# Row sums of phase 1's softmax split over VectorE, GpSimd and TensorE, with the squares moved to GpSimd

### Which function is being tuned?

```python
h = (x - mean) * rsqrt(var + 1e-5) * gamma + beta           # x: 4 x 4096 x 1024, f32
q, k, v = split(h @ w_qkv + b_qkv)                           # 16 heads of 64
attn = softmax(q @ k.T / 8)                                  # rows of 4096 keys
x = layernorm(x + (x + (attn @ v) @ w_out + b_out))
s = x @ Win + bin_                                           # 64 wide
g = einsum('btmh,mh->btm', relu(s[..., None] * W1 + b1), W2) + b2
out = layernorm(x + g @ Wout + bout)
```

### What was edited?

Z of a run in phase 1: VectorE adds 12 key blocks (11 adds), GpSimd adds 8 others (7 adds) into a second buffer, VectorE joins the two at step 13, and TensorE sums blocks 20 to 31 in one burst of 24 matmuls at the end of the run and folds the joined buffer in. GpSimd also takes over the squares of Q and K. Side units are at most 256 columns wide and stand 15 to a run in place of 14. The accumulators are single, no longer alternating by run.

```diff
-OWN_SUMS = (range(6, 16), range(22, 32))
-ADDED = (0, 1, 2, 3, 4, 5, 16, 17, 18, 19, 20, 21)
-
-
-ADD_AT = {1: 1, 2: 2, 3: 3, 4: 4, 5: 5, 9: 6, 10: 7, 11: 8, 12: 9, 13: 10, 14: 11}
+OWN_SUMS = range(20, 32)
+ADDED = (0, 2, 4, 5, 7, 9, 10, 12, 14, 15, 17, 19)
+POOLED = (1, 3, 6, 8, 11, 13, 16, 18)
+ADD_AT = {n: n for n in range(1, len(ADDED))}
+JOIN_AT = 13
...
-    CUTS["V", p] = chain_cuts([256, 256, 384, 256, 256, 384, 256] * 2 if p < NPAIR - 1 else
-                              [256] * 16)
+    CUTS["V", p] = chain_cuts([256] * 15 + [128] * 2)
...
-        order += q + k[:2] + b[:1] + k[2:10] + b[1:2] + k[10:] + v[:2] + b[2:3] + v[2:3] + b[3:] + v[3:]
-    return {8 * (i // 7) + 1 + i % 7: u for i, u in enumerate(order)}
+        order += (q + k[:6] + b[:1] + k[6:13] + b[1:2] + k[13:] + v[:5] + b[2:3]
+                  + v[5:8] + b[3:] + v[8:])
+    return {RUN * (i // 15) + 1 + i % 15: u for i, u in enumerate(order)}
...
+def pooled(it):
+
+    return (len(POOLED) - 1) * (it + 1)
...
-        return ("Z", (D - 8) // RUN, (D - 8) % RUN // 8) if D and D % 8 == 0 else None
+        return ("Z", D // RUN - 1, 0) if D and D % RUN == 0 else None
...
-ADDED_FREED = {NKT * it + ADDED[n] + 16: added(it - 1) + n + 2
-              for it in range(SHARED) for n in (0, 3, 6, 9)}
+ADDED_FREED, POOLED_FREED = {}, {}
+for it in range(SHARED):
+    for n in (3, 7, 11):
+        if n < len(ADDED):
+            ADDED_FREED[NKT * it + ADDED[n - 3] + 16] = added(it - 1) + n
+    for n in (1, 4, 7):
+        POOLED_FREED[NKT * it + POOLED[max(n - 2, 0)] + 16] = pooled(it - 1) + n
+
+
+
+SQUARED = {"Q7": 0, "K7": 1, "K15": 2}
...
-                    for m in range(1, NPAIR - 1):
-                        g.wait_ge(v_m, MISC["V", m, len(CUTS["V", m]) - 1] + 1)
-                        if m + 2 < NPAIR:
-                            weights(m + 2)
-                        if m < 6:
-                            spill(m)
+                    def squares(p, ci):
+
+                        kb, qb = kv_buf(p), (p % 2) * 1536
+                        if ci == 0:
+                            g.wait_ge(v_m, MISC["Q", p, 7] + 1)
+                            qs = qT_sb[:, qb:qb + 1536]
+                            g.tensor_tensor(sq_sb[:, 0:1536], qs, qs, op=ALU.mult)
+                            dst, src = sq_sb[:, 1536:2048], q_of(p, 3)
+                        else:
+                            g.wait_ge(v_m, MISC["K", p, 8 * ci - 1] + 1)
+                            g.wait_ge(t_m, MISC["B", p, ci - 1] + 1)
+                            dst = sq_sb[:]
+                            src = kT_sb[:, kb + 2048 * (ci - 1):kb + 2048 * ci]
+                        g.tensor_tensor(dst, src, src, op=ALU.mult).then_inc(g_sq)
+
+                    def accumulate(it, n):
+
+                        i, done = NKT * it + POOLED[n], pooled(it - 1) + n - 1
+                        acc = added_sums(1)
+                        g.wait_ge(a_exp, i + 1)
+                        if n == 1:
+                            if it >= 1:
+                                g.wait_ge(v_acc, added(it - 1))
+                            g.tensor_tensor(acc, exps(NKT * it + POOLED[0]), exps(i),
+                                            op=ALU.add).then_inc(g_acc)
+                        else:
+                            g.wait_ge(g_acc, done)
+                            g.tensor_tensor(acc, acc, exps(i), op=ALU.add).then_inc(g_acc)
+
+                    for D in range(BUSY):
+                        it = D // RUN
+                        for n in range(1, len(POOLED)):
+                            if POOLED[n] // 2 + 1 == D % RUN:
+                                accumulate(it, n)
+                        if D in UNITS and UNITS[D][0] + str(UNITS[D][2]) in SQUARED:
+                            squares(UNITS[D][1], SQUARED[UNITS[D][0] + str(UNITS[D][2])])
+                        if it and it % 3 == 0 and D % RUN == 3:
+                            m = it // 3
+                            g.wait_ge(v_m, MISC["V", m, len(CUTS["V", m]) - 1] + 1)
+                            if m + 2 < NPAIR:
+                                weights(m + 2)
+                            if m < 6:
+                                spill(m)
...
-                            if n in (7, 15):
-                                squares(p, (n + 1) // 8)
...
                         i, done = NKT * it + ADDED[n], added(it - 1) + n - 1
+                        acc = added_sums(0)
                         v.wait_ge(a_exp, i + 1)
                         if n == 1:
-                            if it >= 2:
-                                v.wait_ge(t_m, MISC["Z", it - 2, 1] + 1)
-                            v.tensor_tensor(added_sums(it), exps(i - 1), exps(i),
+                            if it >= 1:
+                                v.wait_ge(t_m, MISC["Z", it - 1, 0] + 1)
+                            v.tensor_tensor(acc, exps(NKT * it + ADDED[0]), exps(i),
                                             op=ALU.add).then_inc(v_acc)
                         else:
                             v.wait_ge(v_acc, done)
-                            v.tensor_tensor(added_sums(it), added_sums(it), exps(i),
-                                            op=ALU.add).then_inc(v_acc)
+                            v.tensor_tensor(acc, acc, exps(i), op=ALU.add).then_inc(v_acc)
+
+                    def add_pooled(it):
+
+                        v.wait_ge(g_acc, pooled(it))
+                        v.wait_ge(v_acc, added(it) - 1)
+                        v.tensor_tensor(added_sums(0), added_sums(0), added_sums(1),
+                                        op=ALU.add).then_inc(v_acc)
...
+                        if D < BUSY and D % RUN == JOIN_AT:
+                            add_pooled(D // RUN)
...
+                        if i in POOLED_FREED:
+                            s.wait_ge(g_acc, POOLED_FREED[i])
...
-                            t.wait_ge(v_sq, 3 * p + ci + 3)
+                            t.wait_ge(g_sq, 3 * p + ci - 2)
...
-                        more = it < SHARED and n == 1
+                        more = it < SHARED
```

More of the change, by code:

```diff
@@ L99, in side_units @@
         b = [("B", p, n) for n in range(4)]
-        order += q + k[:2] + b[:1] + k[2:10] + b[1:2] + k[10:] + v[:2] + b[2:3] + v[2:3] + b[3:] + v[3:]
-    return {8 * (i // 7) + 1 + i % 7: u for i, u in enumerate(order)}
+        order += (q + k[:6] + b[:1] + k[6:13] + b[1:2] + k[13:] + v[:5] + b[2:3]
+                  + v[5:8] + b[3:] + v[8:])
+    return {RUN * (i // 15) + 1 + i % 15: u for i, u in enumerate(order)}
 def key_blocks(it, n):
-    own = OWN_SUMS[n] if it < SHARED else range(8 * n, 8 * n + 8)
+    own = OWN_SUMS if it < SHARED else range(8 * n, 8 * n + 8)
     return [NKT * it + kt for kt in own]
 def last_sums(it):
-    return 1 if it < SHARED else 3
+    return 0 if it < SHARED else 3
 def added(it):
-    return (len(ADDED) - 1) * (it + 1)
+    return len(ADDED) * (it + 1)
+def pooled(it):
+    return (len(POOLED) - 1) * (it + 1)
 def tail_units():
@@ L383, in build_nc @@
             v_za, v_zm = SEM1("v_za"), SEM1("v_zm")
-            g_one, v_acc = SEM1("g_one"), SEM1("v_acc")
+            g_sq = SEM1("g_sq")
+            g_one, v_acc, g_acc = SEM1("g_one"), SEM1("v_acc"), SEM1("g_acc")
             g_xr, g_zm, g_fin, v_bh = SEM1("g_xr"), SEM1("g_zm"), SEM1("g_fin"), SEM1("v_bh")
@@ L413, in utile, with exps, added_sums @@
                 return u_sb[:, o:o + C]
-            def added_sums(it):
-                b = it % 2 * 4
+            def exps(i):
+                o = (i % 16) * 1024
+                return PT_sb[:, o:o + 1024].rearrange("p (a c) -> p a c", a=4)
+            def added_sums(k):
+                b = 4 * k
                 return attnT_sb[:].bitcast(F32).rearrange(
@@ L725, in _ @@
                     squares0(4096, kT_sb[:, 2048:3584], group0(6, 0))
[L727 to L740, removed]
                     def bound(p, ci):
@@ L806, in read_unit @@
                                             None, op0=ALU.add, op1=ALU.bypass).then_inc(v_m)
-                            if n == 7:
-                                squares(p, 0)
                     def read_sums(it, k):
@@ L823, in read_sums @@
                             v.engine_nop().then_inc(v_z)
-                    def exps(i):
-                        o = (i % 16) * 1024
-                        return PT_sb[:, o:o + 1024].rearrange("p (a c) -> p a c", a=4)
                     def accumulate(it, n):
                         i, done = NKT * it + ADDED[n], added(it - 1) + n - 1
+                        acc = added_sums(0)
                         v.wait_ge(a_exp, i + 1)
                         if n == 1:
-                            if it >= 2:
-                                v.wait_ge(t_m, MISC["Z", it - 2, 1] + 1)
-                            v.tensor_tensor(added_sums(it), exps(i - 1), exps(i),
+                            if it >= 1:
```

(4 more changed lines are left out.)

### What did one profiled run look like?

One profiled execution on the slowest core, in us unless ns is written; L12 is line 12 of the kernel. 1 busy time (PEld: TensorE's weight loads), 2 busy tenths in 40 slices (PEclk: granted clock), 3 DMA queues, 4 the chain that ended last, 5 costly groups with the idle time before them and its releaser, 6 DMA issues.

```text
span 1243.1 us, 36814 instructions; the slowest of 8 cores (1232.8 to 1243.1 us)
## 1 busy us (share of the span) xinstructions
PE 1098.0 (88%) x14514; PEld 541.1 (44%) x14514; DVE 791.2 (64%) x1224; ACT 1130.4 (91%) x1216; POOL 145.1 (12%) x131
## 2 busy tenths in 40 slices
PE   1888999999999999999999999987899989988863
PEld 1565455445555544544554555431343323332331
DVE  6874776676776677777677677633454555654565
ACT  3677999999999999999999999999999999999953
POOL 3750000000000000000000000002221104213200
PEclk9998999999999999999999999999999999999986
DMA  8743003100300300400220000007402125235101
GB/s 236 237 127 94 3 11 78 38 11 12 104 11 12 104 3 12 104 11 11 33 82 11 12 11 11 12 2 161 96 10 80 53 87 161 78 130 161 44 35 68
DMA packets 50577, 79.53 MB, mean 64 GB/s; under 512 B 30444, under 2 KB 30700, under 8 KB 47336
## 3 DMA queue, kind: packets, MB, share of 16 engines
q0 software_dynamic: 14496, 49.30, 14.3%
q1 hardware_dynamic: 35624, 27.77, 8.3%
q10 hardware_dynamic: 288, 0.10, 0.0%
HBM read 64.71 MB, written 21.35 MB: 69 GB/s over the span
## 4 chain that ended last, share of the span: by engine, by line
PE 67%; ACT 14%; issue 11%; DVE 5%; DMA 2%; POOL 1%; DVEq 0%; ACTq 0%; SPq 0%; POOLq 0%
PE banks_ps L1443 18%; PE banks_ps L1468 13%; ACT PT_sb L1220 13%; PE banks_ps L1294 11%; PE banks_ps L1307 9%; PE banks_ps L1417 7%; PE banks_ps L1480 4%; DMA PT_sb<-x 2%; DVE kT_sb L800 1%; ACT xhq_sb L1127 1%; PE banks_ps L1425 1%; PE banks_ps L1520 1%; PE banks_ps L1445 1%; DVE zacc_sb L820 1%; DVE pvs_sb L848 1%
## 5 line engine op out<-in xcount | busy, mean ns | idle before, releaser
L1220 ACT ACTIVATE PT_sb<-banks_ps,negB_sb 128x1024 bf16<-128x1024 f32 x1024 | 1046.1, 1143 | 36.4 <-PE banks_ps L1445 34.5
L1468 PE MATMUL banks_ps<-PT_sb,v_sb 128*64 128x512 bf16 (+1 forms) x2476 | 313.8, 382 | 5.9 <-DVE pvs_sb L848 5.9
L841 DVE TENSOR_TENSOR attnT_sb<-attnT_sb,PT_sb 128x1024 f32<-128x1024 f32 x210 | 255.3, 1215 | 0.5
L1443 PE MATMUL banks_ps<-qT_sb,kT_sb 64*128 64x512 bf16 x768 | 231.1, 381 | 24.5 <-ACT PT_sb L1220 23.0
L1445 PE MATMUL banks_ps<-qT_sb,kT_sb 64*128 64x512 bf16 x768 | 232.6, 383 | 0.0
L1294 PE MATMUL banks_ps<-xhq_sb,wq_sb 128*64 128x256 bf16 (+1 forms) x2880 | 204.7, 285 | 14.8 <-DVE kT_sb L800 10.3
L1294 PEld LDWEIGHTS banks_ps<-xhq_sb,wq_sb 128*64 128x64 bf16 x2880 | 146.7, 110 | 99.2 <-issue 92.0
L1307 PE MATMUL banks_ps<-wq_sb,xhq_sb 128*64 128x128 bf16 x4096 | 135.9, 221 | 10.7 <-DVE v_sb L798 4.6
L1307 PEld LDWEIGHTS banks_ps<-wq_sb,xhq_sb 128*64 128x64 bf16 x4096 | 119.3, 110 | 56.1 <-issue 55.3
L1468 PEld LDWEIGHTS banks_ps<-PT_sb,v_sb 128*64 128x64 bf16 (+1 forms) x2476 | 104.1, 105 | 62.8 <-issue 36.5
L1443 PEld LDWEIGHTS banks_ps<-qT_sb,kT_sb 64*128 64x128 bf16 x768 | 44.2, 93 | 186.7 <-issue 186.4
(11 more groups left out here) (136 smaller groups left out, 892.5 us busy)
## 6 DMA issues: line engine op xcount, KB each, us to landing
PT_sb<-x SPq DMA_DIRECT2D x32, 512.0 KB, 6.6
xhq_sb<-x POOLq DMA_DIRECT2D x16, 512.0 KB, 6.1
zb_sb<-rd SPq DMA_DIRECT2D x62, 128.0 KB, 3.0
wq_sb<-wqkv POOLq DMA_DIRECT2D x24, 256.0 KB, 6.8
kv<-kT_sb POOLq DMA_DIRECT2D x6, 1024.0 KB, 10.1
kv<-v_sb POOLq DMA_DIRECT2D x6, 1024.0 KB, 12.5
kT_sb<-kv POOLq DMA_DIRECT2D x6, 1024.0 KB, 6.3
v_sb<-kv POOLq DMA_DIRECT2D x6, 1024.0 KB, 9.1
```

Of the source, the lines that this page charges most:

```text
L841: v.tensor_tensor(added_sums(it), added_sums(it), exps(i), op=ALU.add).then_inc(v_acc)
L1220: s.activation(out=PT_sb[:, (i % 16) * 1024:(i % 16) * 1024 + 1024], in_=score_ps[:, (i % 3) * 1024:(i % 3) * 1024 + 1024], func=AF.Exp, b ...
L1443: t.matmul(score_ps[:, o:o + 512], kT_sb[0:64, k0:k0 + 128], q[0:64, :], start=True, stop=True)
L1468: ins = t.matmul(pv_ps[c:c + w, :], v_sb[:, vc + c:vc + c + w], PT_sb[:, o:o + 512], start=a, stop=b, skip_group_check=True)
```

### How long did it take before?

| | |
|---|---|
| median of 3 timed runs | 1246.31 us |
| profiled execution: its own time | 1244.65 us |
| profiled execution: span of the slowest core (core 3) | 1243.1 us |
| TensorE busy | 1098.0 us (88%) |
| VectorE busy | 791.2 us (64%) |
| ScalarE busy | 1130.4 us (91%) |
| GpSimd busy | 145.1 us (12%) |
| granted TensorE clock, core 3 | 0.977 |

### What was expected?

ScalarE's exps were taken to bound phase 1. VectorE's slowed adds cost 2.5 us a run, 52 us over 21 runs, less 7 us of gain: 1246 + 45 = 1291 us, range 1239 to 1400.

### Did it help?

Slower: a run takes 13.6% more time than it did.

| | before | after |
|---|---|---|
| median of the timed runs, both kernels side by side | 1249.51 us | 1416.39 us |
| ratio, 95% interval | 1 | 1.136 [1.130, 1.142] |
| profiled span of the slowest core | 1243.1 us | 1414.9 us |
| VectorE busy | 791.2 us | 1011.3 us |
| GpSimd busy | 145.1 us | 629.6 us |

The kernel is 167 us slower, beyond the range that was given (1239 to 1400 us). Parts 1 and 5 of the page after: busy time by engine, then the groups of the exps, of VectorE's adds and of GpSimd's (busy us, mean ns of one, idle before and its releaser).

A forecast was written before the change was run, and what follows sets the result against it.

The forecast's parts named there:

- ScalarE's pace bounds phase 1: Phase 1: ScalarE takes one exp after another, two a step, some 2.05 us, and the rest must fit under it.
- The gain from the new schedule: Phase 1, ScalarE's waits for TensorE from 75 to 740 us: 7 of 22.2 us given back by fewer sum matmuls.
- GpSimd's work fits a run when undisturbed: Phase 1, GpSimd: seven adds, 16.8 us, and a square, some 4.8 us, make 21.6 us in a run of 33 us.
- VectorE's adds are slowed by 0.75 us each: Phase 1, beside GpSimd: a step becomes 2.45 us, 0.4 us over the pace; 2.5 us a run, 52 us in all.
- a full block: Rival, phase 1: up to 2.39 us before each of seven adds a run, 190 us more, near 1430 us; chance 0.12.
- ten steps: Phase 1: the some ten steps a run in which VectorE's slowed add was to put it 0.4 us over the pace.
- the slack of each step: Phase 1: VectorE's read and add take 1.70 of a step's 2.05 us, so part of the 0.75 us is absorbed.
- of the run, 1.5 us: Phase 1: 1.5 us a run of VectorE's lateness absorbed by the score banks and the unit in flight.
- The wait of VectorE's join of the two buffers for GpSimd's last add: Step 13 of a run in phase 1: a wait that can add to the loss; no size given.

### Why was the prediction wrong?

**The main cause.** GpSimd's seven adds a run and VectorE's adds each have two inputs in SBUF, and an add of one engine that comes while the other adds waits for the end of that add. Of 210 adds of VectorE 114 began while GpSimd was adding or squaring, and all 114 waited for its end; five more waited from shortly before an add of GpSimd, and the other 91 kept their time. The mean grew from 1.22 to 2.09 us; with its adds replaced by one-input reduces of the same length the kernel took 1.020 times the time before instead of 1.136, and with GpSimd's adds replaced by memsets 1.009.

**ScalarE's pace bounds phase 1: right.** ScalarE's idle time in front of the exps went from 36.4 to 203.4 us, and these 167.0 us are nearly all of the 171.8 us that the span grew by.

**The gain from the new schedule, 7 us taken from ScalarE's 22.2 us of waiting: right in size, by luck.** With GpSimd's adds left out and the squares back on VectorE the kernel took 1237.81 us, 0.995 of the time before [0.993, 0.997], some 6 us less. But ScalarE's waits for TensorE from 75 to 740 us fell only from 22.2 to 20.5 us; where the rest of the gain comes from is open.

**GpSimd's work fits a run when undisturbed: right.** Seven adds at 2.13 us and a square of 2048 columns at 3.60 us (both from the run with one-input reduces) are 18.5 us of 33 us.

**That VectorE's adds are slowed by 0.75 us each, 52 us in all: this is the step that failed.** It took a normalise of VectorE that lasted 1.55 us beside one of GpSimd, and 0.80 us "with GpSimd idle", for a slowdown that the adds would share, and argued from it against a full block. The runs showed a full block in its place: more than half of the adds waited for the end of GpSimd's instruction, which made the mean 2.09 us, and a 128x1 maximum lasted 1.95 us. The reading of the row was wrong too. More of the same normalises (L522 GpSimd's, L689 VectorE's) in the trace before:

```profile
46.48 3.78 POOL L522 TENSOR_SCALAR attnT_sb<-PT_sb,mv_sb,rstd_sb 128x1024 bf16<-128x1024 f32 x1 [2.07 <-ACT rstd_sb L1109]
...
57.10 3.78 POOL L522 TENSOR_SCALAR attnT_sb<-PT_sb,mv_sb,rstd_sb 128x1024 bf16<-128x1024 f32 x1 [1.14 <-ACT rstd_sb L1109]
...
57.63 1.21 DVE L689 TENSOR_SCALAR attnT_sb<-PT_sb,mv_sb,rstd_sb 128x1024 bf16<-128x1024 f32 x1
...
76.03 3.78 POOL L522 TENSOR_SCALAR attnT_sb<-PT_sb,mv_sb,rstd_sb 128x1024 bf16<-128x1024 f32 x1 [1.15 <-ACT rstd_sb L1109]
...
76.83 0.93 DVE L689 TENSOR_SCALAR attnT_sb<-PT_sb,mv_sb,rstd_sb 128x1024 bf16<-128x1024 f32 x1
```

The normalise of 0.80 us began at 50.05 us, and GpSimd was not idle then: its own ran until 46.48 + 3.78 = 50.26 us. The one of 1.55 us began at 40.81 us, 0.18 us after GpSimd's. It and those of 1.21 and 0.93 us above are one thing: they ended 1.73, 1.74 and 1.73 us after GpSimd's had begun. They waited until it was 0.93 us old, and then took their 0.80 us. That is a wait as well, for a part of GpSimd's instruction, and no slowdown. The prediction had the full block as a rival at 1430 us with a chance of 0.12; 1416 us came, so that rival was right in kind and close in size.

**How the loss adds up was wrong too.** The mean loss of an add, 0.87 us, is not far from 0.75. But the sum spread it evenly over ten steps and let the slack of each step, 0.35 us, and of the run, 1.5 us, swallow two thirds of it. In fact the adds take either 1.21 us or, half of them, over 2.5 us. Such a lump is far over the slack of its step, and the slack of an undisturbed step does not help the next one (this reason is argued, not tested). From the kernel without GpSimd's adds to the changed one VectorE's busy time rose by 1011.3 - 814.3 = 197 us and the time by 159 us: four fifths of the loss reached the end.

**The wait of VectorE's join of the two buffers for GpSimd's last add, named as a possible addition: it added nothing.** In the changed kernel VectorE idled 0.0 us before its 21 joins.

**TensorE's clock** fell as well. In the changed kernel TensorE stood idle 3.73 us for a late read of VectorE, and the 32 matmuls behind that ran at a granted clock of 0.50 (the 1.2 GHz level) and took 1.92 us; 32 others, right after, took 1.08 us. Busy time and clock by stretch, with columns stretch, length, PE, PEld, DVE, ACT, POOL, clock, DMA share, GB/s:

```profile
454.20:456.10 1.90, 1.90 (x34) 1.89 (x36) 1.90 (x1) 0.00 (x0) 1.50 (x1) 0.50 0.00 0
456.90:459.10 2.20, 2.20 (x44) 1.25 (x44) 1.82 (x4) 1.71 (x2) 0.00 (x0) 1.00 0.04 7
```

It follows the late reads and lengthens the stalls, here by 0.84 us, but it does not start them: in the run with memsets in place of GpSimd's adds the mean clock of the cores is back at 0.972 to 0.983.

**The rule was at hand.** The Trainium skill, SBUF — State Buffer, Who interferes with whom, says that a VectorE instruction with two SBUF inputs contends with a GpSimd one that reads SBUF, and not with one that only writes. The runs agree on both halves for VectorE's adds: 1.136 with GpSimd's adds, 1.009 with memsets in their place. The prediction set the rule aside on the strength of a row of other instructions, with one SBUF tensor as input each, and read that row as a slowdown where it shows a wait.

### What carries over to other kernels?

An elementwise operation moved to GpSimd is not off VectorE if it reads SBUF while VectorE runs instructions with two SBUF inputs: wherever the two meet, count them as one engine, 1.22 us and 2.13 us in series here. Measure slack against the longest single wait (one GpSimd instruction), not against the mean, when a stage runs at the pace of another engine. Judge a contention from rows with the same operations and the same number of SBUF inputs as those of the change, on both engines. Take several of them with different starts: where the durations differ and the ends fall together, it is a wait and not a slowdown.

### What did the runs show of the hardware?

- The waiting hides in the duration: a VectorE operation over 128x1 was recorded as busy for 1.95 us, and one over 128x8, with one-input reduces in place of VectorE's adds, for 1.87 us, with no idle time shown; undisturbed each takes 0.16 us. A tiny operation with a large mean is the sign to look for.
- The exclusion works both ways, with unequal loss: GpSimd's adds went from 2.13 to 2.75 us on average (by 0.62 us) and VectorE's from 1.22 to 2.09 us. Whoever comes second waits (but for five adds of VectorE that began while GpSimd issued a DMA and waited for the add behind it), and VectorE's instruction is the shorter one to wait for.
- It is not only two-input instructions that wait: a tensor_scalar of VectorE over 128x128 (0.28 us) took 2.15 us when it came 0.05 us after an add of GpSimd, seven times of seven, and 0.34 to 0.48 us beside memsets. A tensor_reduce over 128x1024 kept its 1.21 us.
- VectorE's normalise of 128x1024 (0.80 us) waits only in parts of GpSimd's normalise (3.78 us). On the eight cores of the kernel before all 28 that began in its first 0.90 us ended 1.72 to 1.74 us after its start, and the ten that began between 2.76 and 3.48 us into it ended 4.32 to 4.33 us after its start. The 18 that began between 0.97 and 2.55 us or after 3.54 us took 0.80 us.
- GpSimd's add of 128x1024 with float32 and bfloat16 inputs took 2.13 us undisturbed, with two float32 inputs 2.39 us in the kernel before; a memset of the same size took 0.95 us and did not disturb VectorE's adds.
- Left open: why a normalise of GpSimd holds VectorE's in two stretches of its time, and an add of GpSimd holds VectorE's add until its end; and how the 2% that stay with one-input reduces divide between the squares and the small operations that still wait.
